# First and last steps of a seven-stage pipeline written out with orders of their own

**Profiler page.** How to read it: one execution, slowest core, us unless ns; L and a number is a source line. 1 busy time by engine, 2 the same in 40 slices (tenths; PEclk the granted TensorE clock), 3 DMA queues, 4 the chain that set the end, 5 groups by cost and what they waited for, 6 DMA issues and landing times.

```text
span 470.1 us, 13242 instructions
## 1 busy us (share of the span) xinstructions
PE 428.2 (91%) x5240; PEld 381.4 (81%) x5240; DVE 294.6 (63%) x798; ACT 345.4 (73%) x817; POOL 319.2 (68%) x517
## 2 busy tenths in 40 slices
PE   1476999999999999999999999999999999999851
PEld 0456889899998998989998989989899999988530
DVE  1234548494957667584949485775758493968552
ACT  5254568787878788697868787887879687777676
POOL 4026468595958687786959586877869595878441
PEclk9867999999999999999999999999999999999986
DMA  7711001010202010111102020101111020100000
GB/s 261 310 29 37 18 22 33 23 31 1 56 1 64 1 41 27 30 35 29 37 3 65 1 64 3 51 15 35 30 30 38 3 63 4 48 13 1 13 0 22
DMA packets 20431, 18.71 MB, mean 40 GB/s; under 512 B 5513, under 2 KB 19474, under 8 KB 19986
## 3 DMA queue, kind: packets, MB, share of 16 engines
q1 hardware_dynamic: 20370, 17.88, 12.4%
HBM read 12.70 MB, written 2.10 MB: 31 GB/s over the span
## 4 chain that ended last, share of the span: by engine, by line
PE 84%; ACT 4%; DVE 3%; DMA 3%; POOL 2%; SPq 1%; issue 1%; ACTq 0%; POOLq 0%; DVEq 0%
PE bank L1134 14%; PE bank L1139 13%; PE bank L990 11%; PE bank L1106 6%; PE bank L1065 6%; PE bank L1000 6%; PE bank L1039 5%; PE bank L1013 4%; PE bank L1055 4%; PE bank L1079 3%; PE bank L1026 3%; DMA x<-in_x_dram 3%; PE bank L1147 2%; PE bank L975 2%; PE bank L1114 2%; PE bank L1097 1%
## 5 line engine op out<-in xcount | busy, mean ns | idle before, releaser
L443 POOL TENSOR_TENSOR bm<-rel_sb,mask_neg 128x512 f32<-128x512 f32 x64 | 81.1, 1289 | 0.0
L1134 PEld LDWEIGHTS bank<-f_xt,w_sb 128*128 128x128 f32 x576 | 68.5, 196 | 6.0 <-issue 5.7
L1134 PE MATMUL bank<-f_xt,w_sb 128*128 128x128 f32 x576 | 72.0, 282 | 0.4 <-DVE a_t L772 0.4
L1139 PE MATMUL bank<-w_sb,h 128*128 128x256 f32 x288 | 67.4, 379 | 0.0
L457 POOL TENSOR_TENSOR a_t<-a_t,a_nm 128x512 f32<-128x512 f32 x64 | 65.3, 1041 | 1.4 <-DVE a_nm L797 1.2
L1139 PEld LDWEIGHTS bank<-w_sb,h 128*128 128x128 f32 x288 | 53.4, 190 | 6.6
L876 DVE SCALAR_TENSOR_TENSOR acc<-bank,cf,acc 128x256 f32<-128x256 f32 x112 | 53.9, 481 | 4.8 <-PE bank L1139 0.7
L650 ACT ACTIVATE h<-bank,col 128x128 f32<-128x128 f32 x144 | 39.7, 354 | 23.0 <-PE bank L1134 23.0
L791 DVE TENSOR_TENSOR a_t<-bank,bm 128x512 f32<-128x512 f32 x64 | 42.4, 684 | 5.0 <-PE bank L1055 4.8
L1000 PE MATMUL bank<-w_sb,a_ctx 128*128 128x256 f32 x128 | 34.9, 396 | 10.4 <-DMA w_sb<-in_weights_dram 10.4
L797 DVE TENSOR_REDUCE a_nm<-a_t 128x4 f32<-128x512 f32 x64 | 41.9, 676 | 0.0
(11 more groups left out here) (136 smaller groups left out, 991.3 us busy)
## 6 DMA issues: line engine op xcount, KB each, us to landing
a_ctx<-in_ctxT_dram SPq DMA_DIRECT2D x32, 128.0 KB, 2.3
a_vb<-a_v SPq DMA_DIRECT2D x96, 25.5 KB, 1.9
w_sb<-in_weights_dram SPq DMA_DIRECT2D x1, 2304.0 KB, 11.6
x<-in_x_dram SPq DMA_DIRECT2D x16, 128.0 KB, 2.2
out_dram<-y SPq DMA_DIRECT2D x16, 128.0 KB, 2.2
w_sb<-in_weights_dram SPq DMA_DIRECT2D x2, 512.0 KB, 6.7
rel_sb<-in_rel_dram SPq DMA_DIRECT2D x1, 1024.0 KB, 12.3
w_sb<-in_weights_dram SPq DMA_DIRECT2D x1, 1024.0 KB, 14.5
```

Of the source, the lines that this page charges most:

```text
L443: g.tensor_tensor(bm[:, UH * u:UH * (u + 1), :], rel_sb[:, UH * u:UH * (u + 1), :], mask_neg[:, None, :].to_broadcast([P, UH, S]), ALU.add ...
L1134: n = t.matmul(o, wslice(off, k, 0, HID, HID), FN.xt[:, k, :], start=(k == 0), stop=(k == KC - 1))
L1139: return t.matmul(home[:, half_ * D:(half_ + 1) * D], h[par][:, e, :], wslice(2 * ATT_W + W1_W, e, 0, D, D), start=first, stop=True)
```

**Starting point.**

| | before |
|---|---|
| median of 3 runs | 473.48 us (472.13 to 474.61) |
| the profiled execution, its own time | 472.06 us |
| span of its profile | 470.1 us |
| TensorE matmul (PE) | 428.2 us busy, 91% |
| VectorE (DVE) | 294.6 us, 63% |
| ScalarE (ACT) | 345.4 us, 73% |
| GpSimd (POOL) | 319.2 us, 68% |
| moved by DMA | 18.71 MB, mean 40 GB/s |

**Reference program.**

```python
# x, ctx: 16 batches of 128 x 256, float32
x = x + tanh(g_xattn[0]) * L0_xattn(layernorm(x), ctx)    # 16 heads, causal window of 16 keys
x = x + tanh(g_ffn[0])   * L0_ffn(layernorm(x))           # shared expert + 8 routed experts, best two weighted
x = x + tanh(g_xattn[1]) * L1_xattn(layernorm(x), ctx)    # 16 heads, full 128 keys, relative bias, mask
x = x + tanh(g_ffn[1])   * L1_ffn(layernorm(x))           # int8-rounded rows times int8-rounded 256x256 matrix
```

**Change tried.** The loop over steps now runs only from s = 6 to 12. What the steps before and after it did is written out as a list of parts for each engine, about 190 to 310 calls on each, in orders of their own; a few plain waits stand among them where a bank changes hands. Some parts have moved by one in `step` because the loop is entered at another place of the same cycle: on TensorE and VectorE the body is the old order rotated. x[1] and ctxT[1] are loaded ahead of all but the first weights, attention 0's weights come in three pieces with the output matrix in a piece of its own, the expert weights come after the first value blocks, and `rhs` is quantised and transposed later, its wait moved to the first product. The x2 tile has four buffers in place of two. The PSUM banks are dealt out anew, and each `freed` wait names one semaphore. ScalarE's table loads stand in the written-out lists where that engine changes function set, and no longer once or twice in every one of the last steps.

```diff
-LAG = 6
-
-STEPS = B + LAG
+FIRST, LAST = 6, 13
...
-        x2 = [sb(f"x2_{i}", [P, D]) for i in range(2)]
+        x2 = [sb(f"x2_{i}", [P, D]) for i in range(4)]
...
+        N_T = {A0.norm: bank[3], FN: bank[5], A1.norm: bank[3]}
+        QK0, V0, QK1, V1 = bank[0], bank[2], bank[3], bank[4]
+        S0, T0, AV0 = (bank[0], bank[6], bank[4], bank[7]), (bank[7], bank[4]), bank[7]
+        S1 = (bank[2], bank[5], bank[1], bank[0])
+        T1 = (bank[1], bank[6], bank[3], bank[5])
+        OA, OG = bank[1], bank[1]
+        O_T = (bank[7], bank[1])
+        RHS_T, RHS_S = bank[1], bank[7]
+        Y0, Y1 = bank[0], bank[7]
...
+        HID_ = (bank[3], bank[2], bank[6])
+        YE = (bank[4], bank[5], bank[0], bank[2])
+        QT, QM = bank[6], bank[6]
...
-            for s in range(STEPS):
+            for s in range(FIRST, LAST):
                 step(s, s % 2)
...
+            def w_part(lo, hi, landed):
+
+                sp.dma_start(w_sb[:, lo:hi], weights[:, lo:hi]).then_inc(landed, 16)
+
             sp.dma_start(col[:, :], cols).then_inc(c_in, 16)
             sp.dma_start(x0[0][:, :], x[0]).then_inc(x_in[0], 16)
             sp.dma_start(A0.ctx[0][:, :, :], ctxT[0]).then_inc(A0.ctx_in[0], 16)
+            w_part(2 * KC * D, 3 * KC * D, wv_in)
+            w_part(0, 2 * KC * D, w0_in)
             sp.dma_start(row[:, :], rows.partition_broadcast(P)).then_inc(row_in, 16)
-            sp.dma_start(w_sb[:, 0:2 * KC * D], weights[:, 0:2 * KC * D]).then_inc(w0_in, 16)
-            sp.dma_start(w_sb[:, 2 * KC * D:ATT_W], weights[:, 2 * KC * D:ATT_W]).then_inc(wv_in, 16)
-            sp.dma_start(rhs_raw[:, :, :], rhsT).then_inc(r_in, 16)
-
-            def later_constants():
-
-                sp.dma_start(w_sb[:, 2 * ATT_W:NW], weights[:, 2 * ATT_W:NW]).then_inc(wf_in, 16)
+            sp.dma_start(x0[1][:, :], x[1]).then_inc(x_in[1], 16)
+            sp.dma_start(A0.ctx[1][:, :, :], ctxT[1]).then_inc(A0.ctx_in[1], 16)
...
+            load_mask(0, 0)
+            load_mask(1, 1)
+            load_wo()
+            load_rhs()
+            load_ctx(0, 0, A1)
+            load_rel()
+            value_blocks(0, 0)
+            load_x(2, 0)
+            load_ctx(2, 0, A0)
+            load_b2()
+            load_experts()
+            load_ctx(1, 1, A1)
+            value_blocks(1, 1)
+            load_x(3, 1)
+            load_w1()
...
             run(sp, step)
...
@@ scalar, the last part of the written-out list @@
+            exps1(15, 1, 3)
+            rounded(14, 0)
+            pt_out1(15, 1, 1)
+            pt_out1(15, 1, 2)
+            pt_out1(15, 1, 3)
+            integers(14, 0)
+            oc_out(15, 1)
+            qt_out(14, 0)
+            ot_out(15, 1, A1)
+            normalise(15, 1, QN)
+            rounded(15, 1)
+            integers(15, 1)
+            qt_out(15, 1)
...
@@ tensor, the first part of the written-out list @@
+            norm_t(0, 0, A0.norm)
+            qk(0, 0, A0)
+            vproj(0, 0, A0)
+            scores0(0, 0, 0)
+            scores0(0, 0, 1)
+            scores0(0, 0, 2)
+            norm_t(1, 1, A0.norm)
+            scores0(0, 0, 3)
+            pe.wait_ge(A0.v_done, 1)
+            vproj(1, 1, A0)
+            weights_t0(0, 0, 0)
+            pe.wait_ge(A0.t_ready, 3)
+            weights_t0(0, 0, 1)
+            weighted0(0, 0, 0)
+            weighted0(0, 0, 1)
+            out_t(0, 0, A0)
+            out_proj(0, 0, A0)
+            qk(1, 1, A0)
+            norm_t(0, 0, FN)
+            logits(0, 0)
+            hidden(0, 0, 0)
...
+            vproj(0, 0, A1)
+            out_proj(1, 1, A0)
+            norm_t(0, 0, A1.norm)
+            rhs_transposed()
+            qk(2, 0, A0)
...
@@ tensor, the last part @@
+            pe.wait_ge(acc_ready, 144)
+            scores1(15, 1, 0)
+            pe.wait_ge(A1.pt_done, 60)
+            scores1(15, 1, 1)
+            scores1(15, 1, 2)
+            vproj(15, 1, A1)
+            pe.wait_ge(acc_ready, 142)
+            scores1(15, 1, 3)
...
+            weighted1(15, 1, 3)
+            q_t(14, 0)
+            gathered_t(15, 1)
+            q_mm(14, 0)
+            out_t(15, 1, A1)
+            out_proj(15, 1, A1)
+            q_t(15, 1)
+            q_mm(15, 1)
```

More of the change, by code:

```diff
@@ L514, in _ @@
             settled(pool)
-            run(pool, step)
+            rstd(0, 0, A0.norm)
+            add_bo(0, 0)
+            rstd(1, 1, A0.norm)
+            mask_values(0, 0)
+            subtract0(0, 0, 0)
+            subtract0(0, 0, 1)
+            rstd(0, 0, FN)
+            bias_mask(0, 0, 0)
+            rounding(0, 0)
+            softplus(0, 0)
+            activation_root(0, 0)
+            add_bo(1, 1)
+            bias_mask(0, 0, 1)
+            bias_mask(0, 0, 2)
+            subtract0(1, 1, 0)
@@ new lines, in _ @@
+            subtract0(1, 1, 1)
+            rstd(2, 0, A0.norm)
+            rstd(0, 0, A1.norm)
+            bias_mask(0, 0, 3)
+            add_bo(2, 0)
+            rstd(1, 1, FN)
+            rounding(1, 1)
+            softplus(1, 1)
+            activation_root(1, 1)
+            subtract1(0, 0, 0)
+            rstd(3, 1, A0.norm)
+            mask_values(1, 1)
+            subtract1(0, 0, 1)
+            subtract0(2, 0, 0)
+            subtract1(0, 0, 2)
+            subtract0(2, 0, 1)
+            subtract1(0, 0, 3)
@@ new lines, in _ @@
+            bias_mask(1, 1, 0)
+            bias_mask(1, 1, 1)
+            bias_mask(1, 1, 2)
+            rstd(1, 1, A1.norm)
+            rstd(2, 0, FN)
+            bias_mask(1, 1, 3)
+            rstd(4, 0, A0.norm)
+            rounding(2, 0)
+            softplus(2, 0)
+            activation_root(2, 0)
+            subtract1(1, 1, 0)
+            subtract0(3, 1, 0)
+            add_bo(3, 1)
+            rstd(0, 0, QN)
+            subtract1(1, 1, 1)
+            subtract0(3, 1, 1)
+            subtract1(1, 1, 2)
@@ new lines, in _ @@
+            mask_values(2, 0)
+            subtract1(1, 1, 3)
+            bias_mask(2, 0, 0)
+            bias_mask(2, 0, 1)
+            bias_mask(2, 0, 2)
+            rstd(2, 0, A1.norm)
+            rstd(3, 1, FN)
+            add_bo(4, 0)
+            bias_mask(2, 0, 3)
+            rstd(5, 1, A0.norm)
+            mask_values(3, 1)
+            final(0, 0)
+            rounding(3, 1)
+            softplus(3, 1)
+            activation_root(3, 1)
+            rstd(1, 1, QN)
+            subtract0(4, 0, 0)
@@ new lines, in _ @@
+            run(pool, step)
+            subtract1(9, 1, 0)
+            subtract1(9, 1, 1)
+            subtract1(9, 1, 2)
+            subtract0(11, 1, 1)
+            subtract1(9, 1, 3)
+            bias_mask(10, 0, 0)
+            rstd(10, 0, A1.norm)
+            bias_mask(10, 0, 1)
+            add_bo(12, 0)
+            rstd(11, 1, FN)
+            bias_mask(10, 0, 2)
+            rstd(13, 1, A0.norm)
+            bias_mask(10, 0, 3)
+            final(8, 0)
+            rounding(11, 1)
@@ new lines, in _ @@
+            rstd(14, 0, A0.norm)
+            rstd(12, 0, FN)
+            final(9, 1)
+            rounding(12, 0)
+            softplus(12, 0)
+            activation_root(12, 0)
+            rstd(10, 0, QN)
+            subtract0(13, 1, 0)
+            subtract1(11, 1, 0)
+            subtract1(11, 1, 1)
+            subtract1(11, 1, 2)
+            subtract0(13, 1, 1)
+            add_bo(13, 1)
+            subtract1(11, 1, 3)
+            bias_mask(12, 0, 0)
+            rstd(12, 0, A1.norm)
@@ new lines, in _ @@
+            bias_mask(12, 0, 1)
+            rstd(13, 1, FN)
+            bias_mask(12, 0, 2)
+            add_bo(14, 0)
+            final(10, 0)
+            bias_mask(12, 0, 3)
+            rounding(13, 1)
+            softplus(13, 1)
+            activation_root(13, 1)
+            rstd(11, 1, QN)
+            subtract1(12, 0, 0)
+            subtract1(12, 0, 1)
+            subtract0(14, 0, 0)
+            subtract0(14, 0, 1)
+            mask_values(13, 1)
+            subtract1(12, 0, 2)
@@ new lines, in _ @@
+            subtract1(12, 0, 3)
+            bias_mask(13, 1, 0)
+            rstd(15, 1, A0.norm)
+            bias_mask(13, 1, 1)
+            rstd(13, 1, A1.norm)
+            rstd(14, 0, FN)
+            bias_mask(13, 1, 2)
+            bias_mask(13, 1, 3)
+            final(11, 1)
+            mask_values(14, 0)
+            rounding(14, 0)
+            softplus(14, 0)
+            activation_root(14, 0)
+            subtract1(13, 1, 0)
+            rstd(12, 0, QN)
+            subtract0(15, 1, 0)
@@ new lines, in _ @@
+            add_bo(15, 1)
+            subtract1(13, 1, 1)
+            subtract0(15, 1, 1)
+            subtract1(13, 1, 2)
+            bias_mask(14, 0, 0)
+            subtract1(13, 1, 3)
+            bias_mask(14, 0, 1)
+            rstd(14, 0, A1.norm)
+            bias_mask(14, 0, 2)
+            bias_mask(14, 0, 3)
+            rstd(15, 1, FN)
+            final(12, 0)
+            mask_values(15, 1)
+            rounding(15, 1)
```

(207 more changed lines are left out.)

1274 lines of the change are left out of this document (1066 added, 208 removed).

**After the run.** Slower: a run takes 0.57% more time than it did.

The changed kernel took 477.75 us (median of 20 runs, 472.43 to 481.74) against 473.07 us (20 runs, 471.51 to 474.91) before. The ratio is 1.0057, with a 95% interval of 1.0034 to 1.0081: slower by about half a per cent. The ratio leaves out executions that lie more than 1.5% above the kernel's fastest, so it is smaller than the ratio of the two medians. The profiled execution took 475.60 us with a span of 473.8 us.

The account below looks back on a forecast made before the run. The prediction took TensorE to bound the kernel, leaving only its idle or slow-clocked time at the two ends to win. Head 9.6 us plus tail 2.8 us made 12.4 us, from 473.5 to 461.1 us; range 454 to 469 us.

Parts of the forecast that it names:

- TensorE bounds the kernel: Steady steps: no TensorE idle time from 100 to 200 us, so only idle or slow-clocked time at both ends is winnable.
- 1.5 us of slow clock: Head, 20 to 30 us at clock 0.53: a fuller head gives back about 1.5 us, here or in the steps behind.
- The head, forecast at 9.6 us: Start of the kernel: earlier x[1], fewer bytes before the first weights, better clock and fewer gaps save 9.6 us together.
- first point: Head: with x[1] ahead of the big loads and the matrix prepared later, TensorE's wait of 5.6 us goes.
- 1.5 forecast: Head, TensorE's wait for the first weights: about a quarter fewer bytes in front of them, put at 1.5 us.
- fewer gaps in the first router and softmax chains: Head: fewer gaps in these first chains were to save 1 us.
- what the head saves passes straight to the end: Steady stretch: the other engines stay below 80% busy, so whatever the head saves should reach the end.
- The tail, forecast at 2.8 us: Last 32 us, one serial chain through attention 1 and batch 15's product: removing only detours saves 2.8 us.
- The table load of 1.28 us: Tail, between the last normalisation and its rounding: this load disappears, 1.28 us.
- The 1.5 us of other waits: Tail, 450 to 460 us: earlier batch 15 steps on VectorE and ScalarE may close a further 1.5 us of TensorE waits.
- The rival of 477 us: All 16 steps: new PSUM assignment and single waits add about 1 us each, giving 477 us; chance of slower 0.03.

**Why the prediction was wrong.**

The forecast was 461 us, 12.4 us faster, with a range of 454 to 469 us and a chance of 0.03 for slower; the kernel became 0.57% slower. **The main cause is the order of parts in the written-out last steps.** With these steps run by the loop on all five engines, and all else of the change kept, the kernel took 470.85 us in place of 477.75. The start of the shared expert's product marks the same point in every batch. From that of batch 10 to that of batch 15 this kernel took 125.9 us in place of 133.7, the time that the kernel before the change takes.

1. *TensorE bounds the kernel, so only idle or slow-clocked time at the two ends can be won.* TensorE does bound it. The step that failed is that the new order was counted only for what it could win: its own cost in the last steps, where TensorE is as full as in the middle, was put at nothing. From 303.9 to 429.7 us the old kernel's TensorE was busy 125.3 of 125.8 us, and the new one needed 132.5 us of busy time for the same matmuls. A full engine leaves nothing to be won by another order, but a good deal to be lost.

2. *What makes the busy time longer.* One mechanism was isolated. The score matmuls of attention 1 use 32 rows of the array, and four units on four different groups of rows overlap: 16 matmuls took 1.17 us together, and 4 alone took 1.12. Moving one of the four units behind the hidden layer in every step of the old kernel cost 17.7 us over 16 steps, 1.1 us each (490.9 us). This is what the Trainium skill states on the page "TensorE: Matmul & The Clock Gate", in the section "Part 3: Packing small matmuls — row/col tiling": matmuls whose operands lie in different row groups run at the same time in the array. The trace agrees, with the two numbers above. The written-out lists split sets of scores in four of the last steps, and in these four the two sets of scores took 4.0 us more than in the loop (13.2 against 9.2 us, by the starts of their matmuls). About 1.7 us more come from 3.4 us at half clock in this trace. The rest of the longer busy time is spread thinly over nearly all kinds of parts, with under 0.5 us on each.

3. *The splits are a part of it, and undoing them alone wins next to nothing.* With the scores put together again in six steps, these four and two of the first, and every other engine's list left alone, the kernel took 475.99 us. That is 1.8 us less by the medians and no less by the ratio to before (1.0070, interval 1.0042 to 1.0099, where the changed kernel has 1.0057 and 1.0041 in its two series). TensorE then waited for the router's weights and for a bank, 0.4 to 2.2 us at a time, where it had not, or for less time, in the changed kernel. Five lists of parts are one schedule, and mending one list moves the cost into waits. Batches 10 to 15 still took 131.1 us, 5.2 more than in the loop, all at full clock: TensorE was busy 2.7 us longer than in the old kernel (127.95 against 125.26) and idle 2.6 us longer (3.15 against 0.54). How these divide among the engines' lists stays open; TensorE's steady order beside the other engines' lists was not tried.

4. *The clock.* The forecast counted 1.5 us of slow clock to be won back in the head. In one execution the head was better (clock 0.85 from 20 to 30 us, against 0.53 before), but in four other traces with the same written-out head batch 0 reached its shared expert at 43.7 to 44.8 us, not at 40.9. Up to 50 us the old kernel's trace has 17.1 us at half clock, and the five with the new head have 6.8, 13.7, 13.7, 13.7 and 17.1. So the half-clocked time shrank by 10.2 us in one of the five, by 3.4 in three and not at all in one; in that last one the first hidden part took 3.76 us, in place of 2.03 in the best. And the change made new dips where there had been none: half clock at 378.6 us in one trace of it, at 91.2, 354.0 and 381.3 us in another. The three from 354.0 us on began within or right behind a run of split-up scores in which TensorE was busy all the time. That the splits cause them is not shown: with one split in every step of the old kernel no such dip came, and with the scores of the new one together one came at 90.7 us. The clock goes with the spread from 472.4 to 481.7 us, where the kernel before lies between 471.5 and 474.9: time and mean clock of the 20 executions have a correlation of -0.90. The Trainium skill says on the same page, under "What's actually happening", that the slow clock is the default state and that activity lifts it; in this trace TensorE was busy for all of the 3.40 us ahead of the falls at 354.0 and 378.6 us, and the clock fell all the same.

5. *The head, forecast at 9.6 us.* At its first point this was right: the wait of 5.6 us for the quantised matrix vanished, TensorE's first wait fell from 10.4 to 9.1 us (1.5 forecast), and the first scores began 7.8 us earlier, the first expert layer 9.5 us. The forecast of 1 us for fewer gaps in the first router and softmax chains missed: ahead of the first expert layer TensorE now waited 3.3 us for the router's weights. The step that failed is *what the head saves passes straight to the end*. Of the 9.5 us, 2.9 were left at batch 3. The next three steps, also written out, took 80.1 us in place of 73.5. The trace with the 9.5 us is the best of its kind: in a second execution of the same kernel the lead was 5.6 us at batch 0 and 0.3 at batch 3, and with only the last steps by the loop it was 6.3 us and then none (124.1 against 123.9 us). With the loop entered at step 4 in place of 6, on top of the last steps by the loop, the kernel took 467.98 us, 2.9 us less by the medians, and the two steps that this returned to the steady order fell from 28.6 and 27.0 us to 25.6 and 25.7. In the first of them TensorE had waited 2.0 us for value blocks, which the DMA queue copies for the weighted sums, and 0.6 us for a bank.

6. *The tail, forecast at 2.8 us.* From the start of batch 15's shared expert to the end the kernel won 1.3 us (40.4 to 39.1). The table load of 1.28 us did disappear, but it had run beside VectorE's scaling of the row: from the last normalisation to the last transposed copy 3.24 us passed in place of 3.69, so it gave 0.45. The 1.5 us of other waits gave at most the remaining 0.85. Fewer table loads are a matter of the end alone: between 304 and 430 us ScalarE had 10 before and 9 after the change, behind 430 us 8 before and 1 after.

7. *The rival of 477 us.* Its time was met by luck, as its mechanism was not. It put about 1 us into every steady step by the new banks and single waits; the steady steps stayed at 25.7 us, and with the same banks and waits and only the last steps by the loop the kernel was faster than before (0.9926, interval 0.9903 to 0.9950).

The account in the profiled executions: 9.5 us won by batch 0, 6.6 lost again to batch 3, 0 in the loop, 7.9 lost from batch 10 to 15, 1.3 won behind it: 3.7 us slower. Of the whole change, the written-out first four steps with their loads, together with the new banks and buffers, are worth having (0.9879 with everything behind them by the loop, interval 0.9837 to 0.9920); one edit of it alone, x[1] and its context loaded ahead of the weights, made the old kernel 2.4 us faster by the ratio (0.9949, interval 0.9930 to 0.9968) and 1.6 by the medians.

**What to carry to other kernels.**

Before an order is changed on an engine that is full, look whether its instructions overlap: compare one group's busy time for 4 and for 16 of them, and keep together what shares the time. Mark one point that every batch passes, and read its times in both traces; TensorE counted as busy for 99.95 of 100 us here while it did 55 matmuls fewer, and these times showed the loss at once, step by step. Keep a written-out beginning as short as the filling of the pipeline demands, and go over to the proven steady order as soon as it can run. Take several traces of a kernel before one of them is called typical: the lead at batch 0 was 9.5 us in one and 5.6 to 6.7 us in four others with the same head.

**What the runs showed of the hardware that was not expected.**

- Sixteen matmuls of 32 rows by 256 columns took 1.17 us side by side in four row groups, and four of them alone 1.12 us. The busy time of this line nearly doubled (1.17 to 2.28 us a step) when one unit's place was changed.
- TensorE's clock fell to half at 354.0 and at 378.6 us with no idle time in the 3.4 us ahead of it, in which the engine did 82 and 66 matmuls, most of them on 32 rows. No trace shows such a fall in a full step of the loop, also where one unit of scores is split off in every step.
- Between executions of one kernel the mean granted clock went from 0.954 to 0.983 and the time from 481 to 472 us.
